# Order of the key/value projection and the transposes of the probabilities in an attention slot

### What does this kernel compute?

```python
x = x + ln(retrieval(ln(x)))             # layer 0, attention
x = x + ln(ternary_ffn(ln(x)))           # layer 0, feed forward
x = x + ln(window_attention(ln(x)))      # layer 1, attention: the change is here
x = x + ln(dequantised_linear(ln(x)))    # layer 1, feed forward

def window_attention(x):
    q, k, v = rope(x @ wq), rope(x @ wk), x @ wv
    scores = einsum('bqhgd,bshd->bhgqs', q, k) * 128 ** -0.5
    scores = where((j <= i) & (j > i - 128), scores, lowest)
    return einsum('bhgqs,bshd->bqhgd', softmax(scores), v) @ wo
```

### Which lines change?

On TensorE the second half of the key and value projection now stands directly behind the first, and the first and second group of transposes come together behind it. VectorE multiplies the keys by cosine and sine ahead of the low part of group 0, and takes the low part of group 1 behind that of the values. ScalarE copies the high part of the values ahead of that of group 1.

```diff
@@ ScalarE, slot(u)
                 if third:
                     pT(0)
-                    pT(1)
                 if first:
                     act.wait_ge(kv_proj, u + 1)
...
                     nc.scalar.activation(v_hi[:, u % 4, :, :], kv[:, :, 1, :], ACT.Copy).then_inc(v_hi_set, 1)
                 if third:
+                    pT(1)
                     pT(2)
                     oT(0)
@@ VectorE, slot(u)
-                if third:
-                    pT(0)
                 if first:
                     kv = bank[(u + 1) % 2][:, :].rearrange("p (t c a f) -> p t c a f", t=2, c=2, a=2)
                     dve.wait_ge(kv_proj, u + 1)
...
                         nc.vector.tensor_tensor(dst[:], kv[:, :, 0, :, :], tab, ALU.mult).then_inc(done, 1)
                 if third:
-                    pT(1)
+                    pT(0)
                 if first:
                     dve.wait_ge(v_hi_set, u + 1)
...
                 if third:
+                    pT(1)
                     pT(2)
                 if first:
                     products(1)
@@ TensorE, slot(u)
                     project_kv(0)
+                    project_kv(1).then_inc(kv_proj, 1)
                 if third:
                     turn_p(0)
-                if first:
-                    project_kv(1).then_inc(kv_proj, 1)
-                if third:
                     turn_p(1)
                 if first:
                     pe.wait_ge(q_sin, 2 * u + 1)
```

### Where does the old version spend its time?

The page is one execution under the profiler, slowest core; times in us unless marked ns, Lnnn a source line. Parts: engine busy times, 40 slices in busy tenths (PEclk is TensorE's granted clock), DMA queues, the critical chain, the costliest instruction groups (busy, mean ns, idle before and its releaser), DMA issues.

```text
span 1047.5 us, 16711 instructions
## 1 busy us (share of the span) xinstructions
PE 972.6 (93%) x5882; PEld 857.6 (82%) x5882; DVE 802.5 (77%) x1734; ACT 419.2 (40%) x1047; POOL 491.8 (47%) x655
## 2 busy tenths in 40 slices
PE   5899959999889889999999999999999999999876
PEld 4677737878668878999999998999999999999665
DVE  6667787888875677877887887787787788787676
ACT  5444443333223244444343434334334343433553
POOL 6855443466751644234443443433443443565553
PEclk9999978999989999999999999999999999999899
DMA  8355324444231000011111011011011010010002
GB/s 311 121 219 222 135 91 162 170 176 156 93 119 41 2 1 1 10 53 40 62 41 62 1 42 61 2 41 62 1 42 61 1 41 31 2 61 31 1 1 81
DMA packets 16069, 74.59 MB, mean 71 GB/s; under 512 B 2161, under 2 KB 2545, under 8 KB 12913
## 3 DMA queue, kind: packets, MB, share of 16 engines
q1 hardware_dynamic: 15984, 73.50, 19.5%
HBM read 71.39 MB, written 2.10 MB: 70 GB/s over the span
## 4 chain that ended last, share of the span: by engine, by line
PE 72%; DVE 12%; issue 6%; POOL 5%; ACT 3%; DMA 1%; DVEq 0%; ACTq 0%; POOLq 0%
PE bank L1178 19%; PE bank L1179 18%; PE bank L1180 18%; PE bank L1386 4%; PE bank L1423 2%; PE bank L1290 2%; PE bank L1291 2%; POOL probs L607 2%; PE bank L1305 2%; PE bank L1204 1%; PE bank L1306 1%; DMA f_raw<-f_w 1%; DVE stats L813 1%; DVE sq_lo L904 1%; ACT acc L630 1%
## 5 line engine op out<-in xcount | busy, mean ns | idle before, releaser
L607 POOL TENSOR_SCALAR probs<-probs,row_inv 128x128 f32<-128x128 f32 (+1 forms) x256 | 104.4, 430 | 138.0 <-DVE row_inv L1151 138.0
L554 POOL TENSOR_TENSOR qT<-q_by_cos,q_by_sin 128x512 f32<-128x512 f32 x64 | 82.7, 1293 | 181.4 <-DVE q_by_sin L1033 181.4
L748 ACT ACTIVATE probs<-probs,neg_max 128x128 f32<-128x128 f32 (+1 forms) x256 | 113.6, 446 | 96.2 <-DVE neg_max L1062 96.2
L1028 DVE TENSOR_TENSOR q_by_cos<-bank,cos_sin_T 128x512 f32<-128x512 f32 x64 | 44.2, 691 | 68.2 <-PE bank L1180 64.3
L1290 PE MATMUL bank<-xn_hi,gu_hi 128*128 128x512 f32 x224 | 90.2, 403 | 4.6 <-ACT silu L715 3.2
L1033 DVE TENSOR_TENSOR q_by_sin<-bank,cos_sin_T 64x512 f32<-64x512 f32 x128 | 88.2, 689 | 4.0
L1291 PE MATMUL bank<-xn_lo,gu_hi 128*128 128x512 f32 x224 | 89.2, 398 | 0.0
L734 ACT ACTIVATE pT_hi<-bank 128x512 fp32r<-128x512 f32 x96 | 57.4, 599 | 63.1 <-PE bank L1386 63.1
L1054 DVE CUSTOM_DVE_ANT_0 probs<-bank,masks 128x128 f32<-128x128 f32 (+1 forms) x256 | 78.0, 351 | 1.6 <-PE bank L1423 0.5
L1178 PE MATMUL bank<-xn_hi,qkv_odd_hi 128*128 128x256 f32 x256 | 75.8, 296 | 0.0
L1037 DVE TENSOR_TENSOR pT_lo<-bank,pT_hi 128x512 fp32r<-128x512 f32 x96 | 65.4, 682 | 12.0 <-ACT pT_hi L734 9.0
(11 more groups left out here) (169 smaller groups left out, 3201.0 us busy)
## 6 DMA issues: line engine op xcount, KB each, us to landing
f_raw<-f_w SPq DMA_DIRECT2D x42, 768.0 KB, 4.2
wo_raw<-a_wo SPq DMA_DIRECT2D x8, 1024.0 KB, 8.5
qkv_even_raw<-l_qkv SPq DMA_DIRECT2D x4, 1536.0 KB, 6.8
qkv_odd_raw<-l_qkv SPq DMA_DIRECT2D x4, 1536.0 KB, 7.1
lwo_even_raw<-l_wo SPq DMA_DIRECT2D x4, 1024.0 KB, 5.3
lwo_odd_raw<-l_wo SPq DMA_DIRECT2D x4, 1024.0 KB, 4.9
a_raw<-a_w SPq DMA_DIRECT2D x8, 320.0 KB, 6.6
x<-x_in SPq DMA_DIRECT2D x8, 256.0 KB, 4.4
```

Source lines behind the costliest of these rows:

```text
L554: nc.gpsimd.tensor_tensor(qT[:, u % 2, :, 2 * j:2 * j + 2, :].rearrange("p t h c -> p h t c"), q_by_cos[:].rearrange("p (h t c) -> p h t c ...
L607: nc.gpsimd.tensor_scalar(probs[:, c], probs[:, c], row_inv[:, j:j + 1], 1.0, ALU.mult, ALU.mult).then_inc(probs_set, 1)
L748: nc.scalar.activation(probs[:, c], probs[:, c], ACT.Exp, bias=neg_max[:, j:j + 1], scale=SCALE, accum_out=row_sum[:, j:j + 1]).then_inc(e ...
```

### How fast was the old version?

| | |
|---|---|
| median of 3 runs | 1049.45 us (1046.43 to 1050.1) |
| the profiled execution, its time | 1049.33 us |
| its span in the trace | 1047.5 us |
| granted TensorE clock, mean | 0.977 |
| busy: TensorE (PE) | 972.6 us, 93% |
| busy: VectorE (DVE) | 802.5 us, 77% |
| busy: ScalarE (ACT) | 419.2 us, 40% |
| busy: GpSimd (POOL) | 491.8 us, 47% |
| chain that ended last | PE 72%, DVE 12%, issue 6%, POOL 5%, ACT 3%, DMA 1% |
| transposes of probabilities, L1386 | 384 matmuls, 59.6 us busy |

### What did the forecast say?

TensorE was taken as the bound in the attention slots. 30 slots at +0.3 us gave +9 us, less 2 us in the first slots: 1049.45 + 7 = 1056.5 us, range 1049.5 to 1062.

### What happened to the run time?

Slower: a run takes 1.1% more time than it did.

The changed kernel takes 1061.09 us (median of 4 runs, 1058.36 to 1061.7) against 1049.3 us before (median of 4, 1046.43 to 1050.1): ratio 1.0112, 95% interval 1.0086 to 1.0138, so 11.8 us slower. The profiled execution took 1060.84 us, its span is 1059.0 us, the mean granted TensorE clock 0.975.

The account below looks back on a forecast made before the run.

Parts of the forecast that it names:

- a stretch without waits gains nothing from earlier releases: Attention slots, 560 to 960 us: TensorE is the bound and never waits, so earlier releases alone cannot shorten the 20 us slots.
- The new wait: Attention slots: TensorE's third transpose group waits for VectorE's low part of the first, 0.66 us later; +0.3 us a slot.
- The 0.05 us allowed for signalling: Between the low part's end at 521.85 us and the third group's start at 521.9: some 0.05 us assumed.
- The saved change between kinds of products: TensorE, each slot: adjacent transpose groups save one change to other products, about 0.08 us, which only lengthens the new wait.
- A gain of 2 us in the first slots from a hidden wait for the probabilities: First attention slots: the moved half projection (1.4 us) hides most of TensorE's 3.0 us wait; at best -3, taken as -2 us.
- The way to the other side: VectorE reaches the key products sooner, the new wait vanishes: 1044 us; chance of faster by over 0.5%: 0.10.

### Why was the prediction right, and where it was not?

**The main cause, as measured.** In the changed kernel VectorE does the low part of the first transpose group (group 0) behind the two key products (keys by cosine and by sine). TensorE's third group (group 2), which needs the same bank, waits for it in every slot from slot 6 on: 20 waits in the 20 slots from 560 to 960 us, where there was none before. The low part ended at 547.70 us and the third group began at 547.76, 0.39 us after the matmul before it where 0.12 is usual. A slot went from 20.10 to 20.39 us, 26 such slots make 7.6 of the 11.8 us. With the order of VectorE and ScalarE changed alone, TensorE's as before, the kernel took 1060.97 us (1.0097 of before); with TensorE's order changed alone, 1052.83 us (1.003). So nearly all of it is the order of VectorE and ScalarE, and the instruction waited for is VectorE's. ScalarE's new order was kept where one VectorE instruction was moved (below), and there the wait was gone.

**The forecast took it that a stretch without waits gains nothing from earlier releases: right.** TensorE had no listed wait from 560 to 960 us before. With TensorE's order changed alone a slot took 20.07 us against 20.10.

**The new wait, forecast at +0.3 us a slot: right in cause and in size.** The forecast shifted the low part by the 0.66 us of the two products, since VectorE's work ahead of them stays where it is. In the traces it does: from the start of the low part of the keys to that of group 0 it is 1.82 us before and 2.47 with the change, 0.65 more. The 0.05 us allowed for signalling was an estimate; the changed kernel shows 0.06. The slots grew by 0.29 us.

**The saved change between kinds of products, 0.08 us a slot, swallowed by the wait: swallowed, yes; the 0.08 us were too large.** Where no wait follows, a slot gained 0.03 to 0.04 us. The two groups side by side take 0.79 us where two apart took 0.35 and 0.36, so they lose about what the saved change gives; where the 0.03 to 0.04 us come from was not taken apart.

**A gain of 2 us in the first slots from a hidden wait for the probabilities: wrong.** This is the step that failed: with the new wait slots 2 to 5 were forecast at 4 x 0.3 - 2 = -0.8 us, and they lost 2.5. The wait for the probabilities did go (3.0 to 0.2 us from 340 to 400 us). But the second group needs bank 2, and so the low part of the keys; that moment is set by VectorE and stayed where it was (the second group began 15.84 us after the scores of slot 1 before, 15.71 with the change), while the half projection that used to fill TensorE's time ahead of it had moved away. That wait grew from 4.0 to 6.8 us, the very amount. A row for it stood in the same view, and the forecast read only its neighbour.

What the first slots then lost has two parts, and the forecast had nothing for the first. In slot 2 two waits of 1.6 and 1.3 us had become one of 2.7 us, and behind it TensorE ran at 1.2 GHz where it had kept 2.4 GHz: the same matmuls took 5.21 instead of 3.97 us, and in slot 3, where the clock fell in both kernels, 5.82 instead of 5.33. That is 1.7 us. The wait ahead of the third group is the other part: slots 4 and 5 grew by 1.0 us together. With the old order in slots 2 to 5 alone these took 89.5 us, against 92.4 with the new and 89.9 before.

**The sum.** +7 us was forecast, 11.8 measured, which is inside the stated range (up to 1062 us) but near its end. Of the 4.8 us between them 3.3 are these first slots (2.5 against -0.8); slots 6 to 31 came out as forecast (7.6 against 26 x 0.3 = 7.8). In the profiled execution 1.4 us lie outside the changed slots (2.06 ahead, -0.67 behind), and it need not be the change's: the scores of slot 1 began at 353.2 us before and at 355.2 with the change, though no instruction ahead of them differs, and over the six kernels traced whose code is the same up to there that moment ranged from 353.2 to 355.2 us, without a pattern in the edits.

**The way to the other side: a real one, but not by this change.** The forecast gave 1044 us if VectorE reached the key products sooner. It didn't, as they stand behind the low part of the second half of the queries, which took 1.54 us and ended at 546.44; the products began at 546.37, 0.97 us after TensorE was through with the projection. With that instruction moved behind the low part of group 0 the kernel took 1045.6 us in one run and a slot 20.05 us, the wait gone. The time before and that one are too close for a single run to call a gain.

**Half a repair is worse.** With the low part of group 0 alone put back ahead of the key products, the wait at the third group vanished, and the kernel took 1066.8 us, slower than the change itself: VectorE stood idle for 0.53 us until ScalarE had the high part of the values, and TensorE waited for the masks that came late behind it and, by the times, for the low part of the outputs. The changed order had something to do in that gap (group 0), the order of before too (group 1).

### What carries over to other kernels?

When two calls are swapped on an engine that is always busy, look at what its neighbours must finish before its next use of the same bank, and move each neighbour's finish by the exact durations from the timeline: a wait of under half a microsecond is found in start-to-start times and in the waits of the weight loads; those of the matmuls show few of them. A wait that is hidden by moving work ahead of it is a gain only if the next wait, from which that work was taken, isn't set by a late engine that the move leaves where it is. Two short waits made into one long one can also cost clock behind it (here 1.2 us in one slot), though their sum is the same. On a second engine that is near its limit, an instruction that stands where this engine would otherwise wait for a third one (here between the sine product and the low part of the values, while ScalarE copies) has a value of its own, and taking it out can cost more than the wait that it cured.

### What did the runs show of the hardware?

VectorE's subtraction of two operands in SBUF (128 x 512, the low part of the queries) took 1.54 us while GpSimd added two SBUF operands for the rotation (544.61 to 545.89 us), and 0.68 us where it was moved behind that. It ended 0.55 us after GpSimd; over slots 6 to 31 of four traces (before, with the change, and with each half of it alone) 0.53 to 0.56 us. Subtractions of the same size with one operand in PSUM took 0.67 us even beside GpSimd's work (547.03, GpSimd busy from 547.19), and at most 0.69 us elsewhere in slots 6 to 31. The Trainium skill, page "SBUF — State Buffer", section "SBUF: two separate sides", says that VectorE and GpSimd share a pair of ports as an exclusive lock, and that a VectorE operation with two SBUF inputs is held until a GpSimd operation that reads SBUF is through. The traces agree: the stretched instruction finishes only behind the GpSimd one, and the ones with an input in PSUM are not stretched.

Two groups of four transposes side by side take 0.79 us to the next product, two apart 0.35 or 0.36 us each: the expected saving of one change of kind (0.08 us) showed as 0.03 to 0.04 us a slot.

TensorE's granted clock depended on how the waits lay, and not only on their sum. In slot 2 it stayed at 1.00 (2.4 GHz) through waits of 1.6 and 1.3 us with half a projection between them. Behind one wait of 2.7 us it was 0.50 (1.2 GHz) for some 3 us, in all four traces with that wait, and the 32 matmuls up to the scores took 5.0 to 5.3 us instead of 3.97.
